# First attention: half of the joins to GpSimd, a quarter of the evictions and the outputs to VectorE

**Trace summary.** How to read it: one execution, slowest core, us unless ns; L and a number is a source line. 1 busy time by engine, 2 the same in 40 slices (tenths; PEclk the granted TensorE clock), 3 DMA queues, 4 the chain that set the end, 5 groups by cost and what they waited for, 6 DMA issues and landing times. The chain is left out here.

```text
span 880.8 us, 14779 instructions
## 1 busy us (share of the span) xinstructions
PE 734.8 (83%) x5026; PEld 346.4 (39%) x5026; DVE 760.4 (86%) x1493; ACT 668.3 (76%) x1418; POOL 179.5 (20%) x206
## 2 busy tenths in 40 slices
PE   6789989988887889632369999999989999999995
PEld 2333333333333333212233121111247666766664
DVE  5999999999999886477777999999658899899986
ACT  3898999899999635623156888888868878878884
POOL 0000000000000000000009617000024545545563
PEclk9799999899999899955579999999999999999998
DMA  4111111111131050170001001000000000000000
GB/s 161 46 63 37 36 53 56 37 36 41 68 91 57 1 155 1 38 251 0 1 12 61 2 1 37 28 11 1 2 1 2 2 1 15 1 2 13 1 14 13
DMA packets 34090, 31.92 MB, mean 36 GB/s; under 512 B 4896, under 2 KB 29728, under 8 KB 34016
## 3 DMA queue, kind: packets, MB, share of 16 engines
q1 hardware_dynamic: 33872, 30.85, 10.8%
q10 hardware_dynamic: 144, 0.13, 0.1%
HBM read 14.13 MB, written 1.05 MB: 17 GB/s over the span
## 5 line engine op out<-in xcount | busy, mean ns | idle before, releaser
L373 DVE TENSOR_REDUCE neg_max<-PS 128x2 f32<-128x1024 f32 x128 | 155.8, 1217 | 4.8 <-PE PS L231 4.7
L892 DVE TENSOR_REDUCE neg_max<-PS 128x2 f32<-128x1024 f32 x128 | 149.5, 1220 | 8.3 <-PE PS L687 7.0
L1809 POOL CAST exp_ring<-exp_ring 128x512 f16<-128x512 f32 x144 | 116.4, 809 | 188.0 <-ACT exp_ring L1788 187.6
L832 ACT ACTIVATE exp_ring<-PS 128x512 f32<-128x512 f32 x256 | 137.4, 601 | 18.5 <-PE PS L727 18.3
L1902 DVE TENSOR_TENSOR exp_ring<-exp_ring 128x512 f16<-128x512 f32 x144 | 105.1, 747 | 13.2 <-POOL exp_ring L1809 5.6
L1729 PE MATMUL PS<-w_high,exp_ring 128*128 128x128 f16 x576 | 103.9, 219 | 12.0 <-DVE exp_ring L1902 11.3
L1783 ACT ACTIVATE exp_ring<-PS 128x512 f32<-128x512 f32 x144 | 85.8, 596 | 32.7 <-PE PS L1717 28.1
L240 PE MATMUL PS<-ident,exp_ring 128*128 128x128 f32 x512 | 84.8, 290 | 25.1 <-ACT turned L315 24.6
L1732 PE MATMUL PS<-w_high,exp_ring 128*128 128x128 f16 x576 | 103.7, 219 | 0.0
L1731 PE MATMUL PS<-w_low,exp_ring 128*128 128x128 f16 x576 | 103.7, 219 | 0.0
L305 ACT ACTIVATE exp_ring<-PS,neg_max 128x512 f32<-128x512 f32 x128 | 90.8, 709 | 13.2 <-DVE neg_max L373 11.3
(11 more groups left out here) (305 smaller groups left out, 1330.3 us busy)
## 6 DMA issues: line engine op xcount, KB each, us to landing
q_stack<-qk_parts SPq DMA_DIRECT2D x57, 128.0 KB, 2.3
k_stack<-qk_parts SPq DMA_DIRECT2D x57, 128.0 KB, 2.3
qk_parts<-in_piwT SPq DMA_DIRECT2D x1, 2048.0 KB, 9.1
w_stage<-in_fcT SPq DMA_DIRECT2D x8, 256.0 KB, 4.6
w_stage<-in_prT SPq DMA_DIRECT2D x8, 256.0 KB, 4.0
x_transposed<-in_xT SPq DMA_DIRECT2D x4, 256.0 KB, 4.8
V<-in_patT SPq DMA_DIRECT2D x1, 512.0 KB, 4.9
spread<-in_spread SPq DMA_DIRECT2D x1, 512.0 KB, 5.7
```

Of the source, the lines that this page charges most:

```text
L373: nc.vector.tensor_reduce(M.nm0[:, n % 4, :], PS[:, bank:bank + 2, :], AX.X, ALU.max, negate=True)\
L832: nc.scalar.activation(M.Pr[:, n % RING, :], PS[:, 4 + n % 3, :], ACT.Exp, scale=A.scale).then_inc(exp_done, 1)
L892: nc.vector.tensor_reduce(cols, PS[:, bank:bank + 2, :], AX.X, ALU.max, negate=True).then_inc(freed, 1)
L1809: nc.gpsimd.tensor_copy(M.hh[n % A.Q], M.sq[n % A.SB]).then_inc(hi_done, 1)
```

**Starting point.**

| | us |
|---|---|
| median of 3 executions (lowest, highest) | 886.77 (883.13, 900.51) |
| the profiled execution, its own time | 882.78 |
| its span in the profile | 880.8 |
| of the span busy: VectorE, TensorE, ScalarE, GpSimd | 760.4, 734.8, 668.3, 179.5 |

**Task.**

```python
dots = jnp.einsum('bhqd,bhkd->bhqk', q, k)          # 16 maps of 512 x 512 for each of 4 batches
attn_w = softmax(dots)
attn_w = attn_w.reshape(B, H, 2, T, T)
attn_w = attn_w[:, :, 0] - lam * attn_w[:, :, 1]     # the "join"
attn = jnp.einsum('bhqk,bhkd->bhqd', attn_w, v)      # then an RMS norm and Wout
```

**Change tried.** On GpSimd, the join of each even step below 120 is done as two instructions, a multiplication of c by the factor and an addition. VectorE keeps the odd steps and the last eight. In place of ScalarE, VectorE takes the turned tiles with n % 8 of 3 and 5 (at the start of its turn of the loop, four steps later) and copies out all products but the last. TensorE's turn waits for the semaphore of the engine that joined, and VectorE's ratio waits until GpSimd has read the factors it writes over.

```diff
@@ -90,6 +92,19 @@
         i = self.place[use]
         return self.order[i - 3] if i >= 3 else None
 
+    def away(self, n):
+
+        return n % 2 == 0 and n < self.AWAY
+
+    def joins(self, n):
+
+        gp = min(n, self.AWAY - 2) // 2 + 1
+        return n + 1 - gp, gp
+
+    def by_vector(self, n):
+
+        return n % 8 in (3, 5) and n + self.TURN < self.N
+
     @staticmethod
     def tile(n):
 
@@ -107,6 +122,10 @@
 
         k = n - 8 - self.TURN - 6
         return k // 8 if k >= 0 and k % 8 == 0 and k // 8 < self.G else None
+
+    def output_by_vector(self, n):
+
+        return self.output(n - 3) if n < self.N else None
 
 
 def attention0(nc, M):
@@ -138,6 +157,8 @@
         inverse = sem("inverse")
         factor = sem("factor")
         joined = sem("joined")
+        scaled_away = sem("scaled_away")
+        joined_away = sem("joined_away")
         turned = sem("turned")
         taken = sem("taken")
         pv_done = sem("pv_done")
@@ -233,7 +254,10 @@
                 mm.then_inc(scored, 1)
 
             def turn(n):
-                pe.wait_ge(joined, n + 1)
+                if A.away(n):
+                    pe.wait_ge(joined_away, A.joins(n)[1])
+                else:
+                    pe.wait_ge(joined, A.joins(n)[0])
                 if n:
                     pe.wait_ge(taken, n)
                 for kt in range(4):
@@ -328,7 +352,7 @@
                 if use is not None and use[0] == "qk":
                     high(use)
                 m = n - A.TURN
-                if 0 <= m < N:
+                if 0 <= m < N and not A.by_vector(m):
                     take(m)
                 if n == N + 1:
 
@@ -343,10 +367,20 @@
                     act.wait_ge(ms, 1)
                     nc.scalar.activation(M.inv[0], PS[:, 4, :], ACT.Sqrt).then_inc(roots, 1)
                 g = A.output(n)
-                if g is not None:
+                if g is not None and n + 3 >= N:
                     act.wait_ge(pv_done, 4 * (g + 1))
                     b, hp = g // 4, g % 4
                     nc.scalar.activation(M.o[:, hp, b * S:(b + 1) * S], PS[:, 7, :], ACT.Copy).then_inc(o_out, 1)
+
+        @block.gpsimd
+        def _(pool):
+            for n in range(N):
+                if A.away(n):
+                    a, c = (M.Pr[:, (2 * n + i) % PRING, :] for i in range(2))
+                    pool.wait_ge(factor, n // 2 + 1)
+                    nc.gpsimd.tensor_scalar(c, c, M.cc[:, n % 8:n % 8 + 1], None, ALU.mult).then_inc(scaled_away, 1)
+                    pool.wait_ge(scaled_away, n // 2 + 1)
+                    nc.gpsimd.tensor_tensor(a, a, c, ALU.add).then_inc(joined_away, 1)
 
         @block.vector
         def _(dve):
@@ -378,6 +412,9 @@
                 g, b, hp, j, qt = A.tile(n)
                 pair = slice(n % 8 - 1, n % 8 + 1)
                 dve.wait_ge(exp_done, n + 1)
+                if n >= 9:
+
+                    dve.wait_ge(joined_away, A.joins(n - 9)[1])
                 nc.vector.reciprocal(M.s2[:, pair], M.s2[:, pair]).then_inc(inverse, 1)
                 dve.wait_ge(inverse, n // 2 + 1)
                 nc.vector.scalar_tensor_tensor(out=M.cc[:, pair], in0=M.s1[:, qt - 1:qt + 1, hp, 2 * b + j],
@@ -405,12 +442,20 @@
             link(nc.vector.tensor_tensor(M.lams[:, 4:5], M.lams[:, 3:4], M.lams[:, 2:3], ALU.subtract))
             link(nc.vector.tensor_scalar(M.nlam[:], M.lams[:, 4:5], -LAMBDA_INIT, None, ALU.add))
             for n in range(N + 1):
+                m = n - A.TURN
+                if m >= 0 and A.by_vector(m):
+                    dve.wait_ge(turned, m + 1)
+                    nc.vector.tensor_copy(turned_tile(m), PS[:, 6, :].rearrange("p (k q) -> p k q", q=P)).then_inc(taken, 1)
                 if n < N and n % 2:
                     ratio(n)
                 if n + A.LEAD < N:
                     maxima(n + A.LEAD)
-                if n:
+                if n and not A.away(n - 1):
                     join(n - 1)
+                g = A.output_by_vector(n)
+                if g is not None:
+                    dve.wait_ge(pv_done, 4 * (g + 1))
+                    nc.vector.tensor_copy(M.o[:, g % 4, g // 4 * S:(g // 4 + 1) * S], PS[:, 7, :]).then_inc(o_out, 1)
                 use = A.extra.get(n - 1)
                 if use is not None:
                     if use[0] == "qk":
```

More of the change, by code:

```diff
@@ L66, in __init__ @@
     def __init__(self):
+        self.AWAY = 32 * B - 8
         self.G, self.N = 4 * B, 32 * B
```

**After the run.** Change in run time: +2.0%.

The kernel takes 903.82 us (902.49 to 905.14) beside a median of 893.34 us for the kernel before, whose executions spread from 883.13 to 900.51 us. The kernel before now and then runs in a slower state (in a later series 900.34 us at a mean clock of 0.908, beside 886.24 us at 0.929), and ratios here compare executions outside it. The ratio is 1.0195, with an interval of 1.0146 to 1.0244: slower by about 17 us, where 881 us had been forecast.

The account below looks back on a forecast made before the run. VectorE was taken to bound the kernel: net 0.8 us of 17.4 saved per eight steps, about 12.5 us over 16 groups, less 0 to 11 us for held joins, leaves about 6 us gained: 881 us, range 867 to 901.

Parts of the forecast that it names:

- the sum: VectorE's work over eight steps, 17.4 us: what counts for the pace, predicted to fall by net 0.8 us.
- the price that GpSimd's help takes from VectorE's joins: VectorE's joins standing while GpSimd works: 0 to 0.7 us in eight steps, 0 to 11 us in all.
- VectorE sets the pace: From 100 to 150 us VectorE is busy 49.57 of 50 us; TensorE's 1.95 us a step is the floor.
- In eight steps VectorE gives up four joins: VectorE loses 2.6 us of joins, gains 1.9 us of copies: net 0.8 us, about 12.5 us over 16 groups.
- The multiplication on GpSimd takes 0.8 to 1.2 us: GpSimd's pair takes 2.2 to 2.6 us; VectorE's join stands up to 0.35 us in two pairs of four.
- TensorE's turn should not wait for GpSimd: TensorE's turn comes two steps after the end of GpSimd's addition, so no wait was expected.
- The strongest way to the other side: Multiplication about 2 us, VectorE's join held about a microsecond, kernel near 906 us; slower by over 2%: 0.15.

**Why the prediction was wrong.**

The main cause of the outcome: the copies from PSUM (turned tiles and products) went to VectorE, which was busy for 98% of the stage already, and GpSimd's help paid back less than they cost. With the copies alone on VectorE and no help from GpSimd the kernel took 922.5 us, 1.042 of before or 37 us more; with half of the joins on GpSimd as well, 1.0195, so that the help was worth 20 us. With the joins on GpSimd but all copies left on ScalarE it took 884.2 us, 0.997 of before: without the 45 copies of 0.68 us there is no loss.

The steps that failed are two terms of the sum: the price that GpSimd's help takes from VectorE's joins, which was sized at less than half of what it was, and VectorE's idle time, which the sum put at nothing: it rose by 0.10 us a step. Step by step:

- *VectorE sets the pace, with TensorE's 1.95 us a step as the floor below it, and what ScalarE is relieved of is worth nothing by itself.* Right on the average only. ScalarE's busy time in 220 us fell from 205.6 to 177.3 us and the kernel became slower. But in two of every four groups of eight steps (about 17 us each), those in which VectorE copies no values (V), TensorE is busy without a gap for 9.74 us while it multiplies the products and makes the next projection, before as after. VectorE was busy for 9.67 of these before and 9.34 after: there relief turns into idle time.
- *In eight steps VectorE gives up four joins (2.6 us) and gets two takes and an output (1.9 us), net 0.8 us less.* The copies ran for 0.68 us each, a little under 0.62 with the overlap of neighbours taken off, and so were sized right. The margin was thin: everything else had to stay as it was.
- *The multiplication on GpSimd takes 0.8 to 1.2 us, the pair 2.2 to 2.6 us, and the join stands for at most 0.35 us in two pairs of four.* This term failed. The forecast gave four times the columns of a row of 0.79 us at most 1.2 us; the multiplication over 128x512 took 1.57 us, the pair 2.92 us with the gap between them. A join that met GpSimd's addition took up to 1.39 us in place of 0.74. Which joins meet it was foreseen: from 60 to 100 us they alternate in pairs, 0.74, 0.74, 1.38, 1.38 us. But a meeting cost 0.64 us, not 0.35; the mean of all joins rose by 0.28 us, or 1.1 us in eight steps, where the forecast had at most 0.7 and counted with half of that. It turned VectorE's gain of 0.8 us into a debt: its busy time rose from 2.136 to 2.200 us a step.
- *TensorE's turn should not wait for GpSimd.* Nearly so: 2.5 us of 220. There was little room left, though: when GpSimd began only behind VectorE's join, it was 17.0 us.
- *The sum is that of VectorE's work.* This failed too: it left idle time out. VectorE's idle time rose by 0.10 us a step on the average of 220 us. Not all of that is plainly the change at work: at full clock it rose by 0.63 us in 24 steps (0.026 us a step), and in 58.5 us in which TensorE's granted clock was 0.85 of full speed on average VectorE stood for 6.7 us. That the sum fails at full clock as well is shown by the kernel with fills on GpSimd that last as long but read nothing. They brought the joins to 742 ns and VectorE's work in 24 steps to 50.85 us, less than the 52.23 before the change. Yet the 24 steps took 54.06 us and not 52.66: VectorE stood for 3.2 us of them. That kernel was 1.3% slower than before.
- *The strongest way to the other side: a multiplication of about 2 us, joins held for about a microsecond, 906 us.* The time came out within about 2 us of that, and this is in part luck: the multiplication was shorter, a meeting cost 0.64 us, and the mechanism is not the main loss. The stretch accounts for about 6 of the 17 us, by the run without reads (1.013) and by the run in which joins and GpSimd never met (1.0138); the intervals of these ratios overlap with that of the change (1.0195).

The Trainium skill, page "SBUF — State Buffer", section "SBUF: two separate sides", says that VectorE and GpSimd share a pair of SBUF ports which one instruction holds to its end, and that a VectorE operation with two SBUF inputs blocks only against a GpSimd operation that reads SBUF. The joins agree with it: 1021 ns on average beside multiplication and addition, 742 ns beside fills of about the same length, which only write. No run shows GpSimd held by VectorE.

Part of VectorE's idle time has a place: the 9.74 us of a group without a copy of V in which TensorE is full (0.07 us idle before, 0.40 after, 0.51 with the fills), and, with the fills, the rest of the group (0.77 of 7.81 us), where ScalarE is the fullest engine. This is read from the traces; no run varied TensorE's load there or the two steps by which the scores run ahead. What stays open is the split of the whole. It isn't TensorE's wait for the PSUM bank of the turned tile alone: with VectorE's takes set one instruction earlier those waits (9.7 us of 220) went, and 24 steps at full clock took 54.73 us in place of 54.88. It isn't the takes alone either: with only the outputs on VectorE its idle time was 0.190 us a step. Open too is whether the lowered clock, which goes with some of the loss, follows from the change.

**What to carry to other kernels.**

Add to the engine that sets the pace only what its relief surely pays for, and count the relief as what is left after the helper has been paid: here four joins of 0.74 us went away from VectorE in eight steps, the joins left took 1.1 us more, and three copies brought 1.9 us. Before GpSimd works beside VectorE, ask which of VectorE's instructions read two SBUF tiles, and whether they can start while GpSimd reads; the maxima, which read PSUM, kept their 1.22 us. And read who sets the pace piece by piece, not on the average of the loop: where another engine has no gap, as TensorE in 9.74 us of the 17.5 us of half of the groups here, relief of the fullest engine buys idle time, which no sum of its busy time shows.

**What the hardware showed that was not expected.**

- A multiplication by one factor per row on GpSimd, 128x512 f32 in place, takes 1565 ns, longer than the addition of two tiles of that size (1268 ns). The Trainium skill, "GPSIMD Engine Reference", section "Engine selection", calls operations with one input roughly line-rate and those with two about twice as slow as VectorE's; for the addition the trace agrees roughly (VectorE's two-input join of that size takes 742 ns), for the multiplication it doesn't, and the measurement decides. A cast of 128x512 to f16 on GpSimd, also with one input but without a factor per row, took 609 ns.
- A VectorE join that starts inside a GpSimd addition ends 0.55 us behind the addition's end: at 125.95, 130.51 and 135.00 us, behind ends at 125.40, 129.96 and 134.45 us.
- GpSimd's own lengths did not change beside VectorE: on average 1562 to 1566 ns for the multiplication and 1268 to 1269 for the addition from 30 to 250 us in every run that had them, also where the two never met (1562 and 1268 ns).
